# Attention scores contracted over the rank of 64 in two row groups, and the row maximum subtracted before the scores are added

## The chip, the cores and the metric

The kernel runs on one core of a Trainium2 chip. The metric is the device time of one launch in microseconds (us). Five engines work side by side and meet at semaphores: TensorE (PE; its weight loads are shown apart, as PEld), VectorE (DVE), ScalarE (ACT), GpSimd (POOL) and SyncE (SP), which issues most of the DMAs. TensorE multiplies a stationary operand (up to 128 rows by 128 columns, put in place by a LDWEIGHTS) with a moving one, and leaves its result in one of eight PSUM banks of 128 partitions by 512 float32.

## The reference, cut to what matters

32 sequences of 256 positions and 128 features go through two layers. Layer 0 is attention with 16 heads and a mixture of 64 experts with a shared expert, layer 1 is linear attention and a gated three-layer network; a layer norm follows each. The change is in layer 0's attention alone:

```python
DIM, RANK, NHEADS = (128, 64, 16)
xq = jnp.einsum('btd,hrd->bthr', x, Q)
xk = jnp.einsum('bud,hrd->buhr', x, K)
scores = jnp.einsum('bthr,buhr->bthu', xq, xk) / sqrt(dim)
attn = jax.nn.softmax(scores, axis=3)
return jnp.einsum('bthu,bud,hde->bte', attn, x, VO)
```

Q and K of a head are 64 by 128. So the scores can be had in two ways: as (x QᵀK) xᵀ, a contraction over the 128 features with QᵀK folded once for all sequences, or as (x Qᵀ)(x Kᵀ)ᵀ, a contraction over the rank of 64.

## The kernel before, in words

Three sequences are in flight in each turn of the outer loop: `attention` works on sequence a, `mid` (router, shared expert, experts, linear attention) on a-1, `ffn` (the gated network) on a-2. A turn has 18 positions. `interleave` writes them out for every engine: at position 0 the attention's "start", at odd positions "scores" of head pair p, at even ones "values" of pair p, and at 17 "end"; each part of the attention is accompanied by what `mid` and `ffn` have at that position (`between`). There are 8 head pairs p. On TensorE the attention's part comes first and `between` after it; on DVE `between` comes first in both "scores" and "values". So the order on each engine is written out by hand, and the engines wait for each other only at semaphores. The experts run for the first few sequences only, while a flag says that one still has room.

Float32 products of full precision are made of three with rounded halves (`three`): high by high, high by low, low by high. Each operand is therefore held twice, as h (rounded to fp32r) and l (the rest).

Per head pair p the attention does this:

- `y`: Y = x QᵀK for both heads of the pair, 6 matmuls of 256 columns into bank Y (lines 530 to 532). ACT copies it to `yh` (L899), DVE writes the rest to `yl` (L1133). Then Y is free for the pair after.
- `guard`: a rough score, high halves alone, from which DVE takes each query's maximum over the keys. One call per block of 128 queries (tc), 2 matmuls of 256 columns into bank G (L561). DVE's `row_max` (L1139) reduces G's 512 columns to two numbers per query block, with the sign turned (`negm`, bf16). G is free again when it is done, and so the second `guard` of a pair is given a position later than the first.
- `scores`: for each block of 128 keys (uc) 3 matmuls of 512 columns into S[uc]; a bank holds both heads, keys on the partitions (L572 to L574).
- `minus_max`: adds the negated maximum to each bank, as a bf16 product of `negm` spread over 128 columns with the identity: 4 matmuls of 128 columns per bank (L583). It comes behind both banks' scores and is what closes them.
- ACT's exponential of each bank into `Ex` (L913), at "scores", for p = 4 (`LATE`) at "values".
- `weigh`: Ex times V, both heads of pair p-1 in one piece at "values" of p (L616), plain float32, which the chip runs as two instructions per matmul: 16 for a pair. The last column of V is ones, so the denominator comes with it. DVE's `combine` (L1146, L1151) divides and adds.

V comes from `v_piece` (24 matmuls of 512 columns for a sequence) at "start" and in "values" of pair 0. Ahead of everything, 16 matmuls of 64 rows (L541, 32 instructions) fold QᵀK from `q_in` and `k_in`, and ACT and DVE split the result into Ah and Al.

Of the kernel before, what the change touches and what calls it, by code (L numbers as in the profile page):

```python
# [30 lines left out]
P = 128  # L31
# [94 lines left out]
def build(nc, A):  # L126
# [5 lines left out]
    R = A["q"].shape[0]  # L132
# [4 lines left out]
    assert (T, D, H, E, FX, TC, HP, KB) == (256, 128, 16, 64, 96, 2, 8, 4)  # L137
# [3 lines left out]
    with ExitStack() as ctx:  # L141
# [13 lines left out]
        Ah, Al = sb("Ah", [P, H * D], F32R), sb("Al", [P, H * D], F32R)  # L155
# [121 lines left out]
        g_ps, negm_sb = sig("g_ps", 2 * HP), sig("negm_sb", 2 * HP)  # L277
# [36 lines left out]
        small_ld, qk_ld = sig("small_ld"), sig("qk_ld")  # L314
# [3 lines left out]
        a_ps, ah_sb, al_sb = sig("a_ps"), sig("ah_sb"), sig("al_sb")  # L318
        split_hi, split_lo = sig("split_hi"), sig("split_lo")

        q_in = Ex[0:R, :, :, :].rearrange("p a b c -> p (a b c)")
        k_in = FF[0:R, 0:2, :].rearrange("p a b -> p (a b)")
# [18 lines left out]
        def _(sp):  # L341
            sp.dma_start(q_in, A["q"]).then_inc(qk_ld.sem, 16)
            sp.dma_start(k_in, A["k"]).then_inc(qk_ld.sem, 16)
            sp.dma_start(xT_in[:], A["xT"][0]).then_inc(xT_ld.sem, 16)
            sp.dma_start(x_res[:], A["x"][0].rearrange("(c p) d -> p c d", p=P)).then_inc(x_ld.sem, 16)
# [179 lines left out]
        def _(pe):  # L525
# [11 lines left out]
            pe.wait_ge(qk_ld.sem, 32)  # L537
            for n in range(4):
                for j in range(4):
                    h = 4 * n + j  # L540
                    ins = mm((M, F, O[0], O[1])[n][:, j * D:(j + 1) * D], q_in[:, h * D:(h + 1) * D], k_in[:, h * D:(h + 1) * D],  # L541
                             start=True, stop=True)
                ins.then_inc(a_ps.sem, 1)

            def y(a, p):

                wait(pe, yl_sb, a, p)
                if isinstance(a, int) and a == 0 and p % 2 == 0:
                    pe.wait_ge(al_sb.sem, p // 2 + 1)
                for j in range(2):  # L550
                    w = slice((2 * p + j) * D, (2 * p + j + 1) * D)
                    ins = three(Y[:, j * T:(j + 1) * T], Ah[:, w], Al[:, w], xh[:], xl[:])
                ins.then_inc(y_ps.sem, 1)

            def guard(a, p, tc):

                wait(pe, yh_sb, a, p + 1)
                wait(pe, negm_sb, a, 2 * p + tc)
                for j in range(2):
                    c = j * T + tc * P  # L560
                    ins = mm(G[:, j * T:(j + 1) * T], yh[:, p % 2, c:c + P], xh[:], start=True, stop=True)  # L561
                ins.then_inc(g_ps.sem, 1)

            def scores(a, p, uc):

                wait(pe, yl_sb, a, p + 1)
                if p == 0:
                    wait(pe, v_sb, a, 5 + uc)
                else:
                    wait(pe, ex_sb, a, 2 * p + uc - 1)  # L570
# [5 lines left out]
            def minus_max(a, p, uc):  # L576

                if uc == 0:
                    wait(pe, negm_sb, a, 2 * p + 2)
                for j in range(2):  # L580
                    for tc in range(TC):
                        c = j * T + tc * P
                        ins = mm(S[uc][:, c:c + P], negm[:, p % 2, tc, j:j + 1].to_broadcast([P, P]), ident_bf[:],  # L583
# [855 lines left out]
```

## Time and profile before

| | us |
|---|---|
| device time, median of 3 runs | 2315.61 |
| lowest and highest | 2315.4, 2316.78 |
| profiled execution, first to last instruction (span) | 2315.5 |
| profiled execution less the median of the runs | -0.1 |
| one sequence, experts off | 60.33 |
| TensorE busy, whole span | 2246.0 |
| VectorE busy | 1556.8 |
| ScalarE busy | 1381.2 |
| GpSimd busy | 709.6 |

Matmuls overlap: the duration of one runs from its first column to its last result, and the next has begun by then. What a matmul costs TensorE is the distance from its start to the next one's start. In the rows it is read from the start times of the timeline, never from the mean duration.

### The profile page before, as it was taken

To read this page: it belongs to the slowest core of one execution; us is meant where nothing else is said; L and a number is where in the kernel's file an instruction comes from. 1 tells how busy PE (TensorE), PEld (TensorE's weight loads), DVE (VectorE), ACT (ScalarE), POOL (GpSimd) and SP (SyncE) were. 2 spreads that over 40 slices of the span, in tenths; PEclk is the share of its full clock that TensorE was granted. 3 is DMA by queue.
4 is the path that set the end of the run, shared out by engine and by line. 5 is a ranking of instruction groups with operands and counts; after the bars stand their busy time and mean duration, and the time that the engine had idled before them with its cause. 6 is when DMAs were issued, how large, how long until landed. Compare 5 with 4: busy or idle time off the path is not lost.

```text
span 2315.5 us, 55153 instructions
## 1 busy us (share of the span) xinstructions
PE 2246.0 (97%) x17386; PEld 2069.5 (89%) x17387; DVE 1556.8 (67%) x5213; ACT 1381.2 (60%) x2926; POOL 709.6 (31%) x989
## 2 busy tenths in 40 slices
PE   8899999999999999999999999999999999999975
PEld 7798998989999999999999999999999999999974
DVE  5576767677766676666766766666666766776651
ACT  4465656565666666666666666666666666666643
POOL 3142424333232232322223232222332223233223
PEclk9899999999999999999999999999999999999986
DMA  3140403123000000000000000000000000000000
GB/s 105 48 121 21 142 13 111 56 72 98 7 7 7 7 5 7 7 7 7 7 7 7 7 7 7 4 5 7 7 7 7 7 7 7 7 7 7 3 4 5
DMA packets 53732, 56.51 MB, mean 24 GB/s; under 512 B 5841, under 2 KB 51633, under 8 KB 53553
## 3 DMA queue, kind: packets, MB, share of 16 engines
q1 hardware_dynamic: 44464, 43.26, 6.4%
q10 hardware_dynamic: 9216, 12.59, 1.8%
q8 instruction: 30, 0.49, 0.1%
q14 instruction: 22, 0.17, 0.0%
HBM read 51.63 MB, written 4.19 MB: 24 GB/s over the span
## 4 chain that ended last, share of the span: by engine, by line
PE 92%; issue 4%; POOL 2%; DVE 1%; ACT 1%; DMA 0%; POOLq 0%; SPq 0%; DVEq 0%; ACTq 0%
PE O L616 19%; PE G L561 5%; PE S L572 5%; PE F L842 5%; PE S L573 5%; PE S L583 5%; PE S L574 5%; PE F L845 5%; PE M L699 4%; PE Y L530 3%; PE Y L532 3%; PE Y L531 3%; PE S L530 2%; PE S L531 2%; PE S L532 2%
## 5 line engine op out<-in xcount | busy, mean ns | idle before, releaser
L1139 DVE TENSOR_REDUCE negm<-G 128x2 bf16<-128x512 f32 x512 | 351.7, 687 | 288.8 <-PE G L561 283.2
L616 PE MATMUL O<-V,Ex 128*128 128x129 f32 x4096 | 500.5, 275 | 0.1
L616 PEld LDWEIGHTS O<-V,Ex 128*128 128x128 f32 x4096 | 478.8, 192 | 0.3 <-issue 0.3
L913 ACT ACTIVATE Ex<-S 128x512 f32<-128x512 f32 x512 | 277.3, 593 | 196.5 <-PE S L583 195.9
L1151 DVE SCALAR_TENSOR_TENSOR acc<-O,rden,acc 128x128 f32<-128x128 f32 x960 | 292.7, 347 | 17.1
L899 ACT ACTIVATE yh<-Y 128x512 fp32r<-128x512 f32 x256 | 152.3, 595 | 153.2 <-PE Y L532 140.8
L444 POOL TENSOR_TENSOR a2l<-FF,a2h 128x512 fp32r<-128x512 f32 x128 | 162.7, 1283 | 228.5 <-ACT a2h L1078 223.9
L572 PE MATMUL S<-yh,xh 128*128 128x512 f32 x512 | 211.9, 414 | 0.0
L1055 ACT ACTIVATE FF<-F,sh 128x256 f32<-128x256 f32 x248 | 104.0, 471 | 175.4 <-PE F L845 175.0
L561 PE MATMUL G<-xh,yh 128*128 128x256 f32 x1024 | 207.9, 285 | 0.3 <-DVE negm L1139 0.3
L1133 DVE TENSOR_TENSOR yl<-Y,yh 128x512 fp32r<-128x512 f32 x256 | 175.9, 687 | 47.6 <-ACT yh L899 47.6
L573 PE MATMUL S<-yl,xh 128*128 128x512 f32 x512 | 201.7, 394 | 0.0
L574 PE MATMUL S<-yh,xl 128*128 128x512 f32 x512 | 201.0, 393 | 0.0
L561 PEld LDWEIGHTS G<-xh,yh 128*128 128x128 f32 x1024 | 175.8, 189 | 28.1 <-issue 4.0
L444 POOL TENSOR_TENSOR a1l<-FF,a1h 128x256 fp32r<-128x256 f32 x128 | 94.2, 736 | 287.1 <-ACT a1h L1050 287.1
L583 PEld LDWEIGHTS S<-ident_bf,negm 128*128 128x128 bf16 x2048 | 115.0, 98 | 69.2 <-issue 69.2
L444 POOL TENSOR_TENSOR a1l<-wgu_in,a1h 128x384 fp32r<-128x384 f32 x128 | 129.2, 1011 | 150.3 <-ACT a1h L950 150.3
L530 PE MATMUL Y<-xh,Ah 128*128 128x256 f32 x512 | 153.3, 300 | 7.8 <-issue 7.8
L583 PE MATMUL S<-ident_bf,negm 128*128 128x128 bf16 x2048 | 158.8, 220 | 0.0
L532 PE MATMUL Y<-xh,Al 128*128 128x256 f32 x512 | 145.3, 284 | 0.0
L531 PE MATMUL Y<-xl,Ah 128*128 128x256 f32 x512 | 144.9, 283 | 0.0
L438 POOL TENSOR_TENSOR veps<-mv,ln_eps 128x2 f32<-128x2 f32 x128 | 25.2, 197 | 379.7 <-DVE mv L1163 379.7
(275 smaller groups left out, 5771.2 us busy)
## 6 DMA issues: line engine op xcount, KB each, us to landing
wgu_in<-in_wgu SPq DMA_DIRECT2D x128, 192.0 KB, 2.3
wd_in<-in_wd ACTq DMA_DIRECT2D x64, 192.0 KB, 2.5
xT_in<-in_xT SPq DMA_DIRECT2D x32, 128.0 KB, 2.1
x_res<-in_x SPq DMA_DIRECT2D x32, 128.0 KB, 2.1
out<-yout SPq DMA_DIRECT2D x32, 128.0 KB, 1.8
stage_in<-in_h SPq DMA_DIRECT2D x8, 256.0 KB, 3.3
stage_in<-in_vo SPq DMA_DIRECT2D x4, 256.0 KB, 7.0
stage_in<-in_w SPq DMA_DIRECT2D x3, 256.0 KB, 2.7
```

What stands on the lines that cost most here:

```text
L444: nc.gpsimd.tensor_tensor(out, full, hi.bitcast(F32), ALU.subtract).then_inc(done.sem, 1)
L530: mm(out, wh, mh, start=True, stop=False)
L532: return mm(out, wl, mh, start=False, stop=True)
L561: ins = mm(G[:, j * T:(j + 1) * T], yh[:, p % 2, c:c + P], xh[:], start=True, stop=True)
L572: mm(S[uc][:], xh[:, u], yh[:, p % 2, :], start=True, stop=False)
L573: mm(S[uc][:], xh[:, u], yl[:, p % 2, :], start=False, stop=False)
L574: mm(S[uc][:], xl[:, u], yh[:, p % 2, :], start=False, stop=False)
L583: ins = mm(S[uc][:, c:c + P], negm[:, p % 2, tc, j:j + 1].to_broadcast([P, P]), ident_bf[:], start=False, stop=(j == 1 and tc == TC - 1))
L616: ins = mm(O[j][:, tc * T:tc * T + D + 1], Ex[:, p % 2, uc, c:c + P], V[:, uc, h, :], start=(uc == 0), stop=(uc == TC - 1))
L913: act_do(Ex[:, p % 2, uc, :], S[uc][:], ACT.Exp, scale=SCALE).then_inc(ex_sb.sem, 1)
L1139: v.tensor_reduce(negm[:, p % 2, tc, :], G[:].rearrange("p (j u) -> p j u", j=2), AX.X, ALU.max, negate=True).then_inc(negm_sb.sem, 1)
L1151: ins = v.scalar_tensor_tensor(out=acc[:, tc, :], in0=o[:, tc, 0:D], scalar=rden[:, h % 2, tc:tc + 1], in1=(x_res if h == 0 else acc)[:, t ...
```

## The change

Q and K are no longer folded. `qk`, arranged by the host, holds for each pair 128 columns of Q (two heads of 64) and 128 of K, so that `y` (still 6 matmuls of 256 columns) gives the queries of both heads in Y's first 256 columns, and the keys of both in its last 256: head j on partitions 64 j to 64 j + 63. Scores and guard contract over these 64 partitions, the two heads in turn, each on its own half of the array's rows and into its own bank. `Al`, `Ah` and the split of Y keep their sizes.

- `guard` is one call per pair: 4 matmuls of 64 rows and 256 columns, into G for head 0 and into Y for head 1. It therefore waits until Y's rest has been taken (`yl_sb`). Both `row_max` of a pair now stand together, Y's first, and the next `y` waits for that one.
- `minus_max` is the first into S, with `start=True`: 4 bf16 matmuls of 256 columns (two blocks of keys at once). It waits for both maxima of its pair.
- `scores` adds 12 matmuls of 64 rows and 256 columns. S[j] now holds head j, and the last two close the two banks.
- `weigh` is called per head; at "values" it stands ahead of and behind `y`. `combine` on DVE follows the same order, and its special cases are gone.
- `v_piece` 6 and 7 move to "start".
- At the launch, the folding (L541) is gone; x comes first, Q and K in four pieces.

```diff
+            def half(j):
+                return slice(j * R, (j + 1) * R)
             def y(a, p):
-                wait(pe, yl_sb, a, p)
+                if p == 0:
+                    wait(pe, negm_sb, a, 0)
+                elif p == 1:
+                    wait(pe, yl_sb, a, 1)
+                else:
+                    wait(pe, negm_sb, a, 2 * p - 1)
...
+                for n in range(2):
+                    w = slice((2 * p + n) * P, (2 * p + n + 1) * P)
+                    ins = three(Y[:, n * T:(n + 1) * T], Ah[:, w], Al[:, w], xh[:], xl[:])
+                ins.then_inc(y_ps.sem, 1)
+            def guard(a, p):
+                wait(pe, yh_sb, a, p + 1)
+                wait(pe, negm_sb, a, 2 * p)
+                wait(pe, yl_sb, a, 2 if p == 0 else p + 1)
+                for tc in range(TC):
+                    for j in range(2):
+                        ins = mm((G, Y)[j][:, tc * T:(tc + 1) * T], yh[half(j), p % 2, tc * P:(tc + 1) * P],
+                                 yh[half(j), p % 2, T:2 * T], start=(tc == 0), stop=(tc == TC - 1),
+                                 skip_group_check=True)
+                ins.then_inc(g_ps.sem, 1)
+            def minus_max(a, p):
+                wait(pe, negm_sb, a, 2 * p + 2)
                 for j in range(2):
...
+                    if p == 0:
+                        wait(pe, v_sb, a, 5 + j)
+                    else:
+                        wait(pe, ex_sb, a, 2 * p + j - 1)
+                    by_key = S[j][:].rearrange("p (u t) -> p u t", u=TC)
+                    for tc in range(TC):
+                        mm(by_key[:, :, tc * P:(tc + 1) * P], negm[:, p % 2, tc, j:j + 1].to_broadcast([P, P]),
+                           ident_bf[:].unsqueeze(1).to_broadcast([P, TC, P]), start=(tc == 0), stop=False,
+                           skip_group_check=True)
+            def scores(a, p):
                 wait(pe, yl_sb, a, p + 1)
...
-                u = slice(uc * P, (uc + 1) * P)
-                mm(S[uc][:], xh[:, u], yh[:, p % 2, :], start=True, stop=False)
-                mm(S[uc][:], xh[:, u], yl[:, p % 2, :], start=False, stop=False)
-                mm(S[uc][:], xl[:, u], yh[:, p % 2, :], start=False, stop=False)
+                for uc in range(TC):
+                    u = slice(T + uc * P, T + (uc + 1) * P)
+                    for n, (k, q) in enumerate(((yh, yh), (yh, yl), (yl, yh))):
+                        for j in range(2):
+                            last = uc == TC - 1 and n == 2
+                            ins = mm(S[j][:, uc * T:(uc + 1) * T], k[half(j), p % 2, u], q[half(j), p % 2, 0:T],
+                                     start=False, stop=last, skip_group_check=True)
+                            if last:
+                                ins.then_inc(s_ps.sem, 1)
...
                 elif part == "scores":
-                    scores(a, p, 0)
+                    minus_max(a, p)
+                    scores(a, p)
                     if p + 1 < HP:
-                        guard(a, p + 1, 0)
-                    scores(a, p, 1)
-                    minus_max(a, p, 0)
-                    minus_max(a, p, 1)
+                        guard(a, p + 1)
                 elif part == "values":
+                    if p > 0:
+                        weigh(a, 2 * p - 2)
                     if p + 2 < HP:
                         y(a, p + 2)
-                    if p + 1 < HP:
-                        guard(a, p + 1, 1)
...
+                    if p > 0:
+                        weigh(a, 2 * p - 1)
```

DVE's maxima, and what stands at its "values":

```diff
+            def row_max(a, p):
+                wait(dve, g_ps, a, p + 1)
                 wait(dve, s_ps, a, 2 * p - 2)
-                v.tensor_reduce(negm[:, p % 2, tc, :], G[:].rearrange("p (j u) -> p j u", j=2), AX.X, ALU.max,
-                                negate=True).then_inc(negm_sb.sem, 1)
+                for j in (1, 0):
+                    v.tensor_reduce(negm[:, p % 2, :, j], (G, Y)[j][:].rearrange("p (t u) -> p t u", t=TC), AX.X,
+                                    ALU.max, negate=True).then_inc(negm_sb.sem, 1)
...
+                    if p > 0:
+                        combine(a, 2 * p - 2)
+                    if p + 2 < HP:
+                        y_low(a, p + 2)
+                    if p > 0:
+                        combine(a, 2 * p - 1)
```

The first sequence's pair 0 on TensorE, before (buffer numbers kept: S0 and S1 are the two score banks; after an arrow stand the moving and the stationary operand):

```order
L572 MATMUL S0<-yh,xh 128x512
L573 MATMUL S0<-yl,xh 128x512
L574 MATMUL S0<-yh,xl 128x512
L561 MATMUL G<-xh,yh 128x256 x2
L572 MATMUL S1<-yh,xh 128x512
L573 MATMUL S1<-yl,xh 128x512
L574 MATMUL S1<-yh,xl 128x512
L583 MATMUL S0<-ident_bf,negm 128x128 x4
L583 MATMUL S1<-ident_bf,negm 128x128 x4
```

and in the changed kernel:

```order
L579 MATMUL S0<-ident_bf,negm 128x2x128 x2
L579 MATMUL S1<-ident_bf,negm 128x2x128 x2
L591 MATMUL S0<-yh 128x256
L591 MATMUL S1<-yh 128x256
L591 MATMUL S0<-yl,yh 128x256
L591 MATMUL S1<-yl,yh 128x256
...
L564 MATMUL G<-yh 128x256
L564 MATMUL Y<-yh 128x256
L564 MATMUL G<-yh 128x256
L564 MATMUL Y<-yh 128x256
```

The maximum's products have moved from the end of the pair to its head, the two banks take turns, and the whole guard of the next pair stands behind the scores.

On DVE, changed kernel, first sequence, from the end of pair 0's values to the middle of pair 2's:

```order
L1144 TENSOR_REDUCE negm<-Y 128x2
L1144 TENSOR_REDUCE negm<-G 128x2
L1151 RECIPROCAL rden<-O 128x2
L1156 SCALAR_TENSOR_TENSOR acc<-O,rden,x_res 128x128 x2
L1136 TENSOR_TENSOR yl<-Y,yh 128x512
L1151 RECIPROCAL rden<-O 128x2
L1156 SCALAR_TENSOR_TENSOR acc<-O,rden,acc 128x128 x2
L1144 TENSOR_REDUCE negm<-Y 128x2
L1144 TENSOR_REDUCE negm<-G 128x2
```

Both maxima of a pair now follow one upon the other, and the combines enclose the split of Y.

## Rows read from the trace of the kernel before

**Rows 1.** The page's busy times, and its chain by engine.

```profile
PE 2246.0 (97%) x17386; PEld 2069.5 (89%) x17387; DVE 1556.8 (67%) x5213; ACT 1381.2 (60%) x2926; POOL 709.6 (31%) x989
PE 92%; issue 4%; POOL 2%; DVE 1%; ACT 1%; DMA 0%; POOLq 0%; SPq 0%; DVEq 0%; ACTq 0%
```

**Rows 2.** Busy time by stretch: one sequence without experts; columns as named.

```profile
core 0: us, PE busy (x) PEld busy (x) DVE busy (x) ACT busy (x) POOL busy (x), PEclk, DMA share, GB/s
1479.78:1540.11 60.33, 60.33 (x485) 55.61 (x484) 41.69 (x138) 37.35 (x75) 17.57 (x26) 1.00 0.02 7
```

**Rows 3.** Group by form, TensorE's guard: count, busy us, mean ns, idle before.

```profile
L561 PE MATMUL G<-xh,yh 128*128 128x256 f32 x1024 | 207.9, 285 | 0.3 <-DVE negm L1139 0.3
```

**Rows 4.** Timeline of TensorE over pair 3: start us, duration us, what.

```profile
1533.33 0.40 PE L572 MATMUL S<-yh,xh 128*128 128x512 f32 x1
...
1534.04 0.40 PE L561 MATMUL G<-xh,yh 128*128 128x256 f32 x2
...
1534.98 0.62 PE L583 MATMUL S<-ident_bf,negm 128*128 128x128 bf16 x8
1535.41 0.36 PE L530 MATMUL Y<-xh,Ah 128*128 128x256 f32 x1
1535.61 0.28 PE L531 MATMUL Y<-xl,Ah 128*128 128x256 f32 x1
...
1536.20 0.40 PE L561 MATMUL G<-xh,yh 128*128 128x256 f32 x2
1536.44 1.95 PE L616 MATMUL O<-V,Ex 128*128 128x129 f32 x16
1538.14 0.36 PE L842 MATMUL F<-a2h,h2h 128*128 128x256 f32 x1
1538.34 0.28 PE L845 MATMUL F<-a2l,h2h 128*128 128x256 f32 x1
```

**Rows 5.** Timeline of TensorE, short matmuls: 64 columns, four-byte and bf16 weights.

```profile
1513.66 0.61 PE L735 MATMUL M<-rw,x1T 128*128 128x64 f32 x4
1514.08 0.37 PE L817 MATMUL F<-x3h,w1h 128*128 128x256 f32 x1
...
1528.02 0.20 PE L748 MATMUL M<-mask,before 128*128 128x64 bf16 x1
1528.06 0.19 PE L749 MATMUL M<-mask,before 128*128 128x64 bf16 x1
```

**Rows 6.** Timeline of the weight loads (PEld): start, duration, idle before.

```profile
1512.75 0.19 PEld L574 LDWEIGHTS S<-yh,xl 128*128 128x128 f32 x1
```

**Rows 7.** Timeline of the other engines near pairs 0 and 5.

```profile
1509.72 0.60 ACT L899 ACTIVATE yh<-Y 128x512 fp32r<-128x512 f32 x1 [0.36 <-PE Y L532]
1510.35 0.69 DVE L1133 TENSOR_TENSOR yl<-Y,yh 128x512 fp32r<-128x512 f32 x1
1512.71 0.69 DVE L1139 TENSOR_REDUCE negm<-G 128x2 bf16<-128x512 f32 x1 [0.68 <-PE G L561]
1544.52 0.84 ACT L1055 ACTIVATE FF<-F,sh 128x256 f32<-128x256 f32 x2 [1.23 <-PE F L845]
1545.37 1.28 ACT L913 ACT_TABLE_LOAD   x1
1546.67 1.09 ACT L913 ACTIVATE Ex<-S 128x512 f32<-128x512 f32 x2
```

**Rows 8.** Timeline of TensorE at the launch; 64*128 is 64 rows.

```profile
8.52 2.07 PE L541 MATMUL M<-FF,Ex 64*128 64x128 f32 x8 [8.52 <-DMA FF<-in_k]
10.39 1.91 PE L541 MATMUL F<-FF,Ex 64*128 64x128 f32 x8
...
15.64 0.58 PE L530 MATMUL Y<-xh,Ah 128*128 128x256 f32 x1
16.02 0.41 PE L531 MATMUL Y<-xl,Ah 128*128 128x256 f32 x1
16.23 0.41 PE L532 MATMUL Y<-xh,Al 128*128 128x256 f32 x1
```

More of the change, by code:

```diff
@@ L131, in build @@
     FX = KX * P // 4
-    R = A["q"].shape[0]
+    R = A["qk"].shape[1] // (2 * H)
     DH = A["w1"].shape[1]
@@ L313, in build @@
         const_sb, half_sb, ones_sb = sig("const_sb"), sig("half_sb"), sig("ones_sb")
-        small_ld, qk_ld = sig("small_ld"), sig("qk_ld")
+        small_ld = sig("small_ld")
+        qk_ld = [sig(f"qk_ld{i}") for i in range(4)]
         vo_ld = [sig(f"vo_ld{i}") for i in range(4)]
@@ L576, in minus_max @@
[L576 to L583, printed above, removed]
-                                 start=False, stop=(j == 1 and tc == TC - 1))
-                ins.then_inc(s_ps.sem, 1)
+                for n in range(2):
+                    w = slice((2 * p + n) * P, (2 * p + n + 1) * P)
+                    ins = three(Y[:, n * T:(n + 1) * T], Ah[:, w], Al[:, w], xh[:], xl[:])
@@ L602, in v_piece, with weigh @@
                 three((S + O)[n % 4][:], xh[:, u], xl[:, u], VOh[:, w], VOl[:, w]).then_inc(v_ps.sem, 1)
-            def weigh(a, p):
-                wait(pe, ex_sb, a, 2 * p + 2)
+            def weigh(a, h):
+                p, j = h // 2, h % 2
+                wait(pe, ex_sb, a, h + 1)
                 if p == 0:
                     wait(pe, v_sb, a, 8)
-                for j in range(2):
-                    h = 2 * p + j
-                    if h >= 2:
-                        wait(pe, comb, a, h - 1)
-                    for tc in range(TC):
-                        c = j * T + tc * P
-                        for uc in range(TC):
-                            ins = mm(O[j][:, tc * T:tc * T + D + 1], Ex[:, p % 2, uc, c:c + P], V[:, uc, h, :],
-                                     start=(uc == 0), stop=(uc == TC - 1))
-                    ins.then_inc(av_ps.sem, 1)
+                else:
+                    wait(pe, comb, a, h - 1)
+                for tc in range(TC):
+                    for uc in range(TC):
+                        c = uc * T + tc * P
+                        ins = mm(O[j][:, tc * T:tc * T + D + 1], Ex[:, p % 2, j, c:c + P], V[:, uc, h, :],
+                                 start=(uc == 0), stop=(uc == TC - 1))
+                ins.then_inc(av_ps.sem, 1)
             def attention(part, a, p, more, between):
@@ L625, in attention @@
                         v_piece(a, n)
-                    guard(a, 0, 0)
                     y(a, 1)
@@ L909, in exponentials @@
             def exponentials(a, p):
-                for uc in range(TC):
-                    wait(act, s_ps, a, 2 * p + uc + 1)
-                    wait(act, av_ps, a, 2 * p - 2)
-                    act_do(Ex[:, p % 2, uc, :], S[uc][:], ACT.Exp, scale=SCALE).then_inc(ex_sb.sem, 1)
+                for j in range(2):
+                    wait(act, s_ps, a, 2 * p + j + 1)
+                    wait(act, av_ps, a, 2 * p + j - 3)
+                    act_do(Ex[:, p % 2, j, :], S[j][:], ACT.Exp, scale=SCALE).then_inc(ex_sb.sem, 1)
             def attention(part, a, p, more, between):
@@ L921, in attention @@
                     y_high(a, 1)
-                    for n in range(4, 6):
+                    for n in range(4, 8):
                         v_copy(a, n)
```

92 lines of the change are left out of this document (26 added, 66 removed).

## Prediction

> **What bounds the kernel now.** I read the page first: TensorE is busy 97% of the span, VectorE 67%, and 92% of the chain that ended last is TensorE's [rows 1]. Then the stretch of one sequence: in 60.33 us TensorE is busy for 60.33, DVE for 41.69 and ACT for 37.35, and the granted clock is 1.00, the full 2.4 GHz [rows 2]. So at no point of a steady turn does TensorE wait for anyone; even the guard, which shares one bank with DVE's maximum, waited 0.3 us in the whole run [rows 3]. What the change does to the time is therefore first what it does to the sum of TensorE's start-to-start distances, and then whether new waits open in a stream that has none.
>
> The third view is the timeline, for these distances [rows 4]. In pair 3, three score matmuls of 512 columns take 1534.04 - 1533.33 = 0.71 us, so six take 1.41 (0.235 each). Two guard matmuls take 0.24, so four take 0.48 (0.12 each). The eight bf16 matmuls take 0.43. The sixteen of `weigh` take 1.70, 0.106 each. `y` takes 0.79: 0.20 for its first and 0.118 for each of the rest, at the full clock. There are 1024 / 4 = 256 pairs in the launch [rows 3], so scores are 361 us of it, guards 123 and the maximum's products 110.
>
> **The part whose price the trace doesn't show** is two matmuls on different halves of the rows. There are 64-row matmuls at the launch, all on the same rows: 8 of them take 1.87 us, 0.234 each. Behind them 256-column matmuls start 0.21 apart, against 0.118 in the steady turn [rows 4, 8], so all of it runs at about half the later pace, and one of 64 rows is no cheaper than one of 128. Of two halves they say nothing. Two bounds can be read. If the halves work fully side by side, a pair of 256-column matmuls costs what one does, 0.118. If not at all, it costs 0.236. In between lies the weight load. Four matmuls of 64 columns with four-byte weights took 0.42 us, 0.105 each, no less than those of 129 columns (0.106), while matmuls of 64 columns with bf16 weights follow each other at 0.04 [rows 4, 5]. So a four-byte weight load of 128 columns holds up the stream for about 0.106 us, however few columns follow. If the two halves' loads go one after the other, a pair costs 0.212.
>
> I take the full overlap. The operands are disjoint in partitions and banks, the order of the matmuls alternates, and issuing is no limit, since the bf16 rows show a load and a matmul in 0.04 us against 0.059 that would be needed. It is a choice between ends, not a reading, and the second rival below is the other end.
>
> The Trainium skill ("TensorEngine Tiling (Array Packing)", Key Properties) says that different tiles can run both their weight loads and their matmuls in parallel, and would give 0.118; its page "TensorE: Matmul & The Clock Gate" (LDWEIGHTS) says that a load's time depends on its columns and not on its rows, which leaves a load of half the rows as dear as a full one; by that and one load at a time it would be 0.212. The launch's 64-row matmuls agree with the second page on the price of one load. No row here shows either for two halves at once.
>
> **The sum for one pair, and for 256.**
>
> Scores: 12 matmuls of 256 columns in 6 twos of 0.118 are 0.71 us, against 1.41: -0.70, or -179 us. Guard: 2 twos are 0.24 against 0.48: -0.24, or -61 us. The maximum's products: four of 256 bf16 columns instead of eight of 128, at the same columns per us, 0.43 again: 0. At the worst they go at the pace of the four-byte ones, 4 x 0.118 = 0.47, +10 us.
>
> Changing from 128 rows to 64 and back: twice a pair, ahead of the scores and behind the guard. The trace has no such change. The lower bound is what a change of number format costs today: the first fp32r matmul behind plain float32 ones is followed after 0.20 us instead of 0.118, so 0.08 [rows 4]. The change ahead of the scores replaces such a step (behind the bf16 ones there is one already), so two changes cost at least 0.16 - 0.08 = 0.08 a pair, +20 us. The upper bound is that nothing overlaps: the last matmul's results come 0.40 - 0.24 = 0.16 after its turn [rows 4], then a load of 0.19 [rows 6]: 0.35 each, 0.70 - 0.08 = 0.62 a pair, +159 us. I take 0.20 each, which is between a format change and a full stop and nearer to the former: 0.40 a pair, +102 us. No gain is possible here, since nothing is skipped.
>
> The rule "changing the tiling mode drains TensorE" (the Trainium skill, same tiling page, Key Properties) speaks against the change. Taken to its end it is the upper bound: the sum would be 57 us dearer.
>
> `weigh` on both sides of `y`: one more step from plain float32 to fp32r, 0.08, in the 5 pairs that have both, 160 in all: +13 us (0 where it saves one behind the second `weigh`).
>
> Waits. `minus_max` now needs both maxima before any score of its pair is computed. Between the guard's end and it stand two `between`s, `weigh` twice (1.70) and `y` (0.79), over 2.5 us, against two maxima, 1.3 us. That hides it in pairs 1 to 7. Three places are short of cover:
>
> - `y` of pair 2 needs Y's maximum of pair 1, and only the router's 0.42 us lies before it [rows 5], against 0.2 and 0.69 for the maximum [rows 7]: 0.45 us.
> - `guard` of pair 0 writes Y and so waits for `yl` of pair 1: copy 0.60, rest 0.69 and three hops after `y` [rows 7], 1.6 us, against 1.4 of V's products (6 x 0.235): 0.25 us.
> - The exponentials of pair 4 come behind a GELU of 0.84 and a table load of 1.28, and end at 1547.76 [rows 7]; TensorE will be there earlier than today, and the first new product needs the bank: 0.3 us.
>
> That is 1.0 us a sequence, +32 us for 32. Queued behind the waiting matmul is all of TensorE's stream, so nothing hides it. Bounds: 0, if DVE and ACT follow TensorE's gain, and twice as much, 64. DVE's own work doesn't change (same 512 maxima, same splits). At 41.69 us of work in a shortened 57 us turn it is 73% busy, not a bound.
>
> The launch: 32 instructions from 8.52 to 15.64 go [rows 8]. V's splits and the first weights come behind on DVE at the same pace, so of the 7.1 us I count -3; bounds 0 and -7.
>
> Sum: -179 - 61 + 0 + 102 + 13 + 32 - 3 = -96 us. The profiled execution had a span of 2315.5, 0.1 below the median of the runs, so no correction: 2315.5 - 96 = 2219.5, and I say 2219. This case's own range is 2315.5 - 240 + 20 - 7 = 2089 with all lower bounds, and 2315.5 - 240 + 10 + 159 + 13 + 64 = 2321 with all upper ones; 2130 to 2300 holds most of it.
>
> **Rivals.**
>
> Loads one after the other (slower than before). Twelve loads of 0.106 are 1.27 us, so scores gain 0.14; four are 0.42, and the guard gains 0.06: -0.20 a pair, -51 us. The rest stays: +102 + 13 + 32 - 3 = +144. That gives +93, 2408 us; with the lower bounds of the changes and no waits 2285, with the upper 2500. It decides as soon as two changes of rows cost more than 0.20 us a pair. For it: the float32 loads are at their floor already, PEld is busy 55.61 of 60.33 us [rows 2], and a stream of halves needs twice as many loads for the same product. Against it: the halves share no partition.
>
> No overlap at all. 12 x 0.118 = 1.42 us for the scores, 0.47 for the guard: no gain, +144 remain, 2459 us. For it: nothing in the trace shows two matmuls at once. Against: it would make two row groups pointless, and the load floor shows that load and matmul are separate stages at least.
>
> The gain is made and turned into waits. For it: TensorE's stream is in program order, so that every late maximum holds up `weigh` and all the rest behind it, and DVE is at 69% [rows 2]. Against it: the maxima stand right behind `between`, ahead of the combines. It decides where DVE's backlog before the two maxima is over the 1.2 us or so that TensorE's 2.5 us leave. If TensorE waits 0.5 us for `negm` or for Y's maximum in every pair, 128 us come back in place of 32: the sum is 0, 2316 us, give or take 30.
>
> **Chances.** Full overlap as summed 0.58; loads one after the other 0.27; none 0.07; gain turned into waits 0.08. Full overlap is nearly always faster (0.56); of the second case 0.05 lies below the old time, of the last 0.03. "Same" is within 0.2%, 4.6 us, about what a measurement of this kernel tells from no change: 0.04 in all. Faster 0.63, slower 0.33. Two cases of opposite sign hold most of the chance, so the range is wide: 2120 to 2415 leaves out the extremes of the first case below, and about half of the second and the third above, some 0.2. The likeliest case's own range is 2130 to 2300.
>
> **What the profile after will show.** Right: score matmuls in twos that start within some tens of ns, 0.118 from two to two; 0.7 us from the first score to the guard; one sequence in about 57.5 us. The loads' rival shows 64-row loads end to end at 0.106 and scores of 1.27 us. The changes show as the distance from the last `negm` product to the first score beyond its own 0.107, and from the last guard matmul to the next. Waits show as idle time of TensorE with DVE's `negm` as releaser at `y` and at `minus_max`; today there is none. The prediction is wrong if the scores of a pair take over 1 us, if a change of rows costs over 0.35, or if TensorE idles over 2 us a sequence.

## The result, and the profile after

| | before | after |
|---|---|---|
| device time, median, us | 2315.72 (4 runs) | 2288.99 (4 runs) |
| lowest and highest | 2315.4, 2316.78 | 2286.46, 2291.53 |
| ratio, 95% interval | | 0.9884 [0.987, 0.9898] |
| profiled execution, span | 2315.5 | 2284.7 |
| one sequence, experts off | 60.33 | 59.63 |

The change gains 26.7 us, 1.2%, where 96 were forecast. The time is in the range and on the right side; the size is little over a quarter of the one predicted. The page of the changed kernel answers to [rows 1]:

```profile
PE 2139.8 (94%) x17867; PEld 1929.9 (84%) x17867; DVE 1570.6 (69%) x5213; ACT 1388.9 (61%) x2926; POOL 710.0 (31%) x989
PE 72%; ACT 11%; issue 6%; POOL 6%; DVE 5%; DMA 0%; ACTq 0%; POOLq 0%; SPq 0%; DVEq 0%
```

TensorE's busy time fell by 106 us, and it now stands still for 145 us (2284.7 - 2139.8) instead of 70. The chain that ended last is TensorE for 72% of the span and no longer for 92%. The work went, and waits came in its place. The same is seen in the window of one steady sequence, which answers to [rows 2]; the second row is one of two sequences, of 26, that took longer:

```profile
1491.08:1550.71 59.63, 57.17 (x500) 51.41 (x498) 42.14 (x137) 37.57 (x76) 17.55 (x26) 1.00 0.02 7
1064.66:1125.79 61.13, 58.68 (x500) 52.58 (x499) 42.11 (x138) 37.62 (x75) 17.55 (x27) 0.97 0.02 6
```

In 59.63 us TensorE is busy for 57.17, so 2.46 us of each sequence are idle; before, busy and length were both 60.33. What TensorE waits for, as sums over the whole run (us in total, times, longest us):

```profile
PE F L822 <- DVE FF L1338: 42.9, 31, 1.4
PE F L859 <- POOL a2l L445: 17.5, 33, 2.9
PE Y L531 <- POOL a1l L445: 15.6, 5, 4.1
PE O L624 <- issue: 13.5, 28, 1.6
```

The third of these was there before, at 14.2, and 5.1 of the second. All but the third come to 74 us, and none waits for the attention. L822 and L859 are products of the gated network, on the sequence two behind, and L624 behind "issue" is `weigh` after the read of the experts' flag. The wait that the prediction and its fourth rival spoke of, for `negm`, comes to 1.0 us in the whole run.

The timeline of TensorE from pair 0 to position 2 shows both sides, the overlap and the largest wait (start us, duration us, what; it answers to [rows 4]):

```profile
1491.08 0.60 PE L579 MATMUL S<-ident_bf,negm 128*128 128x256 bf16 x4
1491.61 0.39 PE L591 MATMUL S<-yh 64*128 64x256 f32 x2
1491.83 0.28 PE L591 MATMUL S<-yl,yh 64*128 64x256 f32 x2
...
1492.31 0.28 PE L591 MATMUL S<-yh,yl 64*128 64x256 f32 x2
1492.43 0.28 PE L564 MATMUL G<-yh 64*128 64x256 f32 x1
1492.43 0.28 PE L564 MATMUL Y<-yh 64*128 64x256 f32 x1
...
1493.85 0.28 PE L823 MATMUL F<-x3l,w2h 128*128 128x256 f32 x1
...
1494.57 0.28 PE L533 MATMUL Y<-xh,Al 128*128 128x256 f32 x1
1496.25 0.39 PE L822 MATMUL F<-x3h,w1h 128*128 128x256 f32 x1 [1.41 <-DVE FF L1338]
```

The twelve scores go in six twos, 0.12 us apart, and the first guard follows 0.82 after the first score, against 1.41 for six of 512 columns before. The loads keep up:

```profile
1491.61 0.19 PEld L591 LDWEIGHTS S<-yh 64*128 64x128 f32 x2 [0.21 <-issue]
1491.71 0.19 PEld L591 LDWEIGHTS S<-yl,yh 64*128 64x128 f32 x2
1491.83 0.19 PEld L591 LDWEIGHTS S<-yh,yl 64*128 64x128 f32 x2
```

Two loads of 64 rows start every 0.12 us, where four-byte loads of 128 rows in the kernel before came to one in 0.105 at best [rows 5]. The 0.21 of idle time ahead of the first two belongs to the change from 128 rows to 64: in the experiment with full rows, below, the loads have none there.

Then the wait. The gated network makes its product in two halves. After the first (to 1493.85), ACT takes `fth` from F, DVE makes `ft` and FF, and only then may TensorE write F again at 1496.25. DVE's own timeline shows where it was:

```profile
1493.48 0.68 DVE L1144 TENSOR_REDUCE negm<-G 128x2 bf16<-128x512 f32 x1
1494.07 0.35 DVE L1253 MAX8 top<-M 128x8 f32<-128x64 f32 x2
...
1495.26 0.41 DVE L1336 SCALAR_TENSOR_TENSOR ft<-fth,F 128x256 f32<-128x256 f32 x1
1495.71 0.48 DVE L1338 SCALAR_TENSOR_TENSOR FF<-F,s12half,ft 128x256 f32<-128x256 f32 x1
```

The router's choice of experts stands between the maxima and `ft` and takes 1.2 us, although `fth` was ready at about 1494.6. Before, the order on DVE was the same, and it did no harm. Timelines of the kernel before, same place, DVE and then TensorE:

```profile
1514.38 0.36 DVE L1255 MAX8 top<-M 128x8 f32<-128x64 f32 x2 [0.97 <-PE M L735]
...
1516.03 0.48 DVE L1340 SCALAR_TENSOR_TENSOR FF<-F,s12half,ft 128x256 f32<-128x256 f32 x1
```

```profile
1515.36 0.40 PE L561 MATMUL G<-xh,yh 128*128 128x256 f32 x2
...
1516.99 0.28 PE L817 MATMUL F<-x3h,w1h 128*128 128x256 f32 x1
```

Between the two halves stood `y` (0.72), the second guard (0.24) and V's pieces 6 and 7 (1.40); DVE's FF began at 1516.03, took 0.48, and was done 0.5 us before TensorE came to need it. The change took the guard and both pieces away from there and left `y` alone. That is 1.64 us of cover, less the 0.5 that it had to spare: 1.1 us. Most of the rest of the wait comes from DVE, where both maxima of a pair now stand right ahead of the router's choice: it starts 0.67 us after the network's first product (1493.40 to 1494.07), and before 0.30 (1514.08 to 1514.38).

At the launch the first `y` starts at 6.39 in place of 15.64 [rows 8], and waits there for the rest of x:

```profile
6.39 0.55 PE L531 MATMUL Y<-xh,Ah 128*128 128x256 f32 x1 [6.39 <-DVE xl L1124]
```

One steady sequence, before and after. The waits are worked out from the starts of all of TensorE's matmuls in the two windows (each distance less the usual one of its kind); the first row is what they leave of 59.63 - 60.33:

| us in one sequence | predicted | measured |
|---|---|---|
| the array's own work: scores, guard, maximum's products, changes of rows, `y` between | -3.9 | -4.1 |
| waits at the three places that were foreseen | +1.0 | +0.5 |
| ahead of the network's first product at position 2, cause open | 0 | +0.2 |
| DVE's FF, ahead of the network's second product | 0 | +1.57 |
| POOL's a2l, ahead of the third layer | 0 | +0.60 |
| the flag, behind the guard of pair 4 | 0 | +0.50 |
| sum | -2.9 | -0.7 |

### The profile page after: what moved, and what is told of

Same layout as the page of the kernel before. It is cut to its first block, busy times and chain, and to the rows that moved or that the text cites. A ratio compares the mean times of both kernels' runs of the same rounds, so it can differ in the third digit from the quotient of the medians.

```text
span 2284.7 us, 55859 instructions
## 1 busy us (share of the span) xinstructions
PE 2139.8 (94%) x17867; PEld 1929.9 (84%) x17867; DVE 1570.6 (69%) x5213; ACT 1388.9 (61%) x2926; POOL 710.0 (31%) x989
## 4 chain that ended last, share of the span: by engine, by line
PE 72%; ACT 11%; issue 6%; POOL 6%; DVE 5%; DMA 0%; ACTq 0%; POOLq 0%; SPq 0%; DVEq 0%
PE O L624 15%; PE S L591 7%; PE F L847 5%; PE F L850 5%; PE M L704 4%; POOL a2l L445 4%; PE S L579 4%; ACT Ex L918 3%; PE S L531 2%; PE Y L531 2%; PE S L532 2%; PE S L533 2%; PE Y L532 2%; PE Y L533 2%; PE O L531 2%
## 5 line engine op out<-in xcount | busy, mean ns | idle before, releaser
L624 PE MATMUL O<-V,Ex 128*128 128x129 f32 x4096 | 533.5, 277 | 13.6 <-issue 13.5
L624 PEld LDWEIGHTS O<-V,Ex 128*128 128x128 f32 x4096 | 491.5, 191 | 23.8 <-issue 18.7
L1144 DVE TENSOR_REDUCE negm<-Y 128x2 bf16<-128x512 f32 x256 | 177.1, 692 | 244.6 <-PE Y L564 239.5
L1144 DVE TENSOR_REDUCE negm<-G 128x2 bf16<-128x512 f32 x256 | 174.6, 682 | 0.0
L591 PE MATMUL S<-yh 64*128 64x256 f32 x1024 | 171.2, 331 | 0.0
L579 PE MATMUL S<-ident_bf,negm 128*128 128x256 bf16 x1024 | 158.2, 276 | 0.0
L591 PE MATMUL S<-yh,yl 64*128 64x256 f32 x1024 | 144.8, 280 | 0.0
L591 PE MATMUL S<-yl,yh 64*128 64x256 f32 x1024 | 144.7, 279 | 0.0
L1151 DVE RECIPROCAL rden<-O 128x2 f32<-128x2 f32 x512 | 82.1, 160 | 89.2 <-PE O L624 84.7
L591 PEld LDWEIGHTS S<-yh 64*128 64x128 f32 x1024 | 96.7, 186 | 54.3 <-issue 54.3
```

The costliest lines, as they stand in the source:

```text
L579: mm(by_key[:, :, tc * P:(tc + 1) * P], negm[:, p % 2, tc, j:j + 1].to_broadcast([P, P]), ident_bf[:].unsqueeze(1).to_broadcast([P, TC, P] ...
L591: ins = mm(S[j][:, uc * T:(uc + 1) * T], k[half(j), p % 2, u], q[half(j), p % 2, 0:T], start=False, stop=last, skip_group_check=True)
L624: ins = mm(O[j][:, tc * T:tc * T + D + 1], Ex[:, p % 2, j, c:c + P], V[:, uc, h, :], start=(uc == 0), stop=(uc == TC - 1))
L1144: v.tensor_reduce(negm[:, p % 2, :, j], (G, Y)[j][:].rearrange("p (t u) -> p t u", t=TC), AX.X, ALU.max, negate=True).then_inc(negm_sb.sem, 1)
```

## The experiments

The first four ran on one chip with a common median of before of 2315.79 us, the next four with 2317.35, the last two with 2315.76. Ratios are against these. "Sequence" is the distance from one sequence's first product of V to the next one's, experts off.

### Is it the two halves?

`half` of the changed kernel, so that both heads use the same rows, or all of them:

```diff
             def half(j):
-                return slice(j * R, (j + 1) * R)
+                return slice(0, R)        # e1_same_half
+                return slice(0, P)        # e2_full_rows
```

> Both heads on the same half of the rows (head 1 reads head 0's rows, so its output is head 0's): same instructions, same number of changes between 128 and 64 rows, but no two halves. Theory (the halves run side by side, which hides 6 of 12 score matmuls and 2 of 4 guard matmuls at 0.118 each): the scores of a pair take 1.5 us instead of 0.82, the guard 0.24 more, so a sequence is 6 to 7.5 us longer, less about 1.5 us of waits that the longer stream covers: near 65 us a sequence, 2450 us in all. Rival (the gain came from somewhere else, the order of the work): within 10 us of the changed kernel.

> Scores and guard contract over all 128 rows (both heads summed, so the scores are not the reference's): the same instructions as with both heads on one half, but no change of rows. Against that one it gives the price of the changes. Theory (entering costs 0.09 before and 0.02 more behind than a change of format, leaving 0.09 and 0.02: 0.2 to 0.28 a pair): 50 to 70 us less than with one half. Rival 1 (full drain, 0.35 each): 160 us less. Rival 2 (a change costs no more than one of format): 20 us less.

Measured: one half for both, 2444.84 us, 1.0549 [1.0531, 1.0568]; full rows, 2335.36 us, 1.007 [1.0044, 1.0095]. Pair 0 with one half, timeline of TensorE:

```profile
1496.61 0.60 PE L579 MATMUL S<-ident_bf,negm 128*128 128x256 bf16 x4
1497.14 0.50 PE L591 MATMUL S<-yh 64*128 64x256 f32 x2
...
1498.67 0.28 PE L564 MATMUL G<-yh 64*128 64x256 f32 x1
```

and with all rows:

```profile
1503.17 0.60 PE L579 MATMUL S<-ident_bf,negm 128*128 128x256 bf16 x4
1503.53 0.48 PE L591 MATMUL S<-yh 128*128 128x256 f32 x2
...
1505.40 0.28 PE L564 MATMUL Y<-yh 128*128 128x256 f32 x1
1505.52 0.55 PE L740 MATMUL M<-rw,x1T 128*128 128x64 f32 x4
```

On one half the scores take 1.53 us a pair instead of 0.82, and the guard's matmuls start 0.12 apart one by one. Without the two halves there is no gain: with one half for both, the same kernel is 5.5% slower than before and 156 us slower than the change (some 31 of it by the clock in the profiled execution, below).

Between the two experiments lies the price of changing the number of rows, since the matmuls are the same in number and columns. The sequences without a fall of the clock (below) are 66.08 and 62.75 us, 3.3 apart, or 0.42 for each of eight pairs. But that difference isn't the price alone: the first has a wait for DVE's `coef` (0.26 us of idle time, 0.52 by the start times) that the second hasn't, and the second has 0.37 more at other places. Summed from the start times around each pair, where neither waits, the changes cost 0.38 a pair, 3.0 a sequence, and 0.19 more stand behind the guard of pair 0 at "start": 3.2 a sequence, 102 us over 32. In the timelines one sees where it lies. The four products of the maximum start 0.11 apart; from the first of them to the first score it is 0.53 with a change of rows behind them (1496.61 to 1497.14, and 1491.08 to 1491.61 in the changed kernel) and 0.36 without (1503.17 to 1503.53), so 0.17 lies there. From the last guard matmul to the next it is 0.21 with and 0.12 without, so 0.09. The step from that next matmul to the one behind it takes 0.10 more, and 0.02 lie among the scores. The expectation for the full rows had 0.2 to 0.28 a pair and so 50 to 70 us; the medians are 110 us apart. It had 0.02 for the step behind the next matmul. In the two profiled executions, which are 99 us apart, falls of the clock account for about 5 of it.

The Trainium skill says that a change of the tiling mode, here of the number of rows, drains TensorE ("TensorEngine Tiling (Array Packing)", Key Properties). Taken as a full stop with nothing overlapped, that was 0.62 us a pair by the prediction's upper bound; 0.38 were measured, so the stop is there but is shorter than this bound.

### Do the waits come from the order on DVE and POOL?

Theory: the places in DVE's and POOL's programs that were covered before are uncovered now, and are mended by order alone, with TensorE's program untouched. Rival: DVE and POOL are too busy, and waits move elsewhere. The set of positions at which the network's part comes ahead of `mid` is given per engine:

```diff
-            pipeline(dve, attention, mid, ffn, NB)
+            pipeline(dve, attention, mid, ffn, NB, (2, 5, 13))      # e3: network ahead of router at 2
-            pipeline(pool, attention, mid, ffn, NB)
+            pipeline(pool, attention, mid, ffn, NB, (5, 12, 13))    # e4: as well; a2l ahead of qf
```

> The changed kernel, with VectorE alone taking the network's product ahead of the router's at position 2. TensorE's order is the same. Theory (TensorE's 1.4 us idle in each sequence before the second product of w1, w2 is DVE's two maxima and the router's 1.2 us ahead of the gate product): the wait falls from 1.4 to about 0.2 us, a sequence is 58.4 us instead of 59.63, and with it go the two short drops of the clock: -35 us, 2254. Rival (the next releaser takes its place: the router's mask comes 0.9 us later, and the shared expert waits for it): under 10 us gained.

> As the one before, and GpSimd alone takes the low half of the last hidden layer ahead of qf at position 12. Theory (the 0.6 us that TensorE waits in each sequence within the w3 products is GpSimd's 0.73 for qf ahead of them): 0.6 us a sequence less, -17 us beside the one before. Rival (qf, now 2.5 us later, is what the linear attention's product waits for): no gain or a loss.

Measured: with DVE's order 2272.14 us, 0.9812 [0.9796, 0.9829], sequence 59.17; with both 2248.29 us, 0.971 [0.9694, 0.9726], sequence 58.40. The largest waits with DVE's order alone:

```profile
PE F L822 <- DVE FF L1338: 25.5, 31, 0.8
PE F L859 <- POOL a2l L445: 17.2, 32, 2.9
```

and with both orders:

```profile
PE F L822 <- DVE FF L1338: 25.6, 31, 0.8
PE Y L531 <- POOL a1l L445: 16.5, 6, 4.1
```

The wait for a2l is gone with POOL's order: it was POOL's product qf, 0.73 us, that stood ahead of it. The order on POOL brought 23.9 us, where 17 were expected. The wait for FF shrank from 1.41 to 0.83 only, about half of the fall that was expected, and DVE's order brought 16.9 us of the 35. Where the rest of the wait comes from is seen in the timelines of that kernel, ACT and then DVE:

```profile
1484.07 0.48 ACT L1070 ACTIVATE fth<-F,s1half 128x256 f32<-128x256 f32 x1 [0.40 <-PE F L823]
```

```profile
1484.57 0.42 DVE L1336 SCALAR_TENSOR_TENSOR ft<-fth,F 128x256 f32<-128x256 f32 x1 [0.54 <-ACT fth L1070]
```

DVE now waits for ACT itself. From the last product of the first half to the first of the second it is 1.5 us at least, through ACT and two steps of DVE, and TensorE has only `y`, 0.7 us, to put into it. DVE's order has nothing left to give here; more work of TensorE in between would cover it.

### Is it the change, or would the orders have helped before?

The same two orders put on the kernel before.

> The kernel before, with the same two orders mended on VectorE and GpSimd. Theory (there TensorE never waits, so these orders cost nothing): within 4 us of the kernel before. Rival (the two orders are gains of their own, and the changed kernel with them should be compared with this one): 20 us or more less.

Measured: 2321.16 us, 1.0018 [1.0009, 1.0028], sequence 60.38 against 60.33. So the orders give nothing where TensorE never waited (they cost 3.8 us, within the 4 that were expected): the 40.7 us that they bring to the changed kernel (2288.99 - 2248.29) are waits that the change opened.

### The missing cover on TensorE

`v_piece` 7, with ACT's copy of it, goes back to the values of pair 0; base is the kernel with both orders.

```diff
-                    for n in range(6, 8):
-                        v_piece(a, n)
+                    v_piece(a, 6)
...
+                        if p == 0:
+                            v_piece(a, 7)
```

> On the same base: V's last product back behind y at values of pair 0 (0.70 us), as the kernel before had both. Theory (TensorE idles 0.8 us there because only y, 0.7 us, stands between the first and the second w1, w2 product, whose round trip over ACT and DVE is 1.5 us; the two V products that stood there were moved to the start): the idle time goes, and 0.3 to 0.4 us come back at the first negm product, whose maxima lose that cover: net -0.3 to -0.4 us a sequence, -10 us. Rival: the whole wait moves to the maxima, 0.

Measured: 2233.06 us, 0.9643 [0.9627, 0.9659], sequence 57.90, 0.50 less than with the orders alone. The wait of TensorE that is new in this kernel:

```profile
PE S L579 <- ACT V L912: 6.3, 28, 0.2
```

The wait for FF has left the list: three more matmuls, 0.70 us, now stand in it, and the distance ahead of the network's second product is 0.27 over its usual one. A small new wait has come, where the first product into S waits for ACT's copy of a piece of V, 0.2 us in 28 turns. So 0.70 of cover brings 0.50, and the time falls by 15.2 us. The maxima, which the expectation feared for, are not what this product waits for. Both pieces put back were not tried. Of the versions tried that hold for every input, this is the fastest.

### The flag

In these inputs the experts run for four sequences. The experiment leaves out TensorE's read of the flag, and its branch to the experts, for the sequences behind those; base again is the kernel with both orders, and its result holds for these inputs only.

```diff
+            def late_mid(b, pos):
+                if pos == 7:
+                    pe.sem_inc(rgu_ps.sem, E)
+                    pe.sem_inc(rT_ps.sem, rT_ps.per)
+                    pe.sem_inc(rd_ps.sem, rd_ps.per)
+                else:
+                    mid(b, pos)
```

> On the same base: TensorE alone doesn't read the flag of the experts from sequence 4 on (it is 0 there); the others do as before. Theory (TensorE's sequencer takes 1.5 us for the flag, and less than that is queued in the array ahead of it since scores and guard got shorter; 0.5 us are exposed in each sequence): 0.5 us a sequence less, 27 sequences, -13 us. Rival (the gap is weigh waiting for DVE or ACT): 0.

Measured: 2232.85 us, 0.9645 [0.9629, 0.9661], sequence 57.98, 0.42 less. TensorE behind the guard of pair 4, first in the changed kernel and then without the flag:

```profile
1513.08 0.28 PE L564 MATMUL G<-yh 64*128 64x256 f32 x1
1513.79 1.13 PE L624 MATMUL O<-V,Ex 128*128 128x129 f32 x8 [0.44 <-issue]
```

```profile
1482.49 0.28 PE L569 MATMUL G<-yh 64*128 64x256 f32 x1
1482.70 1.16 PE L629 MATMUL O<-V,Ex 128*128 128x129 f32 x8
```

0.71 us become 0.21. TensorE's sequencer needs about 1.5 us for the read, the branch and the semaphores. In the kernel before its records show it at this from 1533.12 to 1534.5, while the array had scores, guard and the maximum's products queued up to 1535.41 [rows 4]. In the changed kernel it is at it from 1512.16 to 1513.73, and the last guard matmul's turn is over at about 1513.2. The work that had covered the sequencer was made shorter, and 0.5 us of the sequencer came out. The experiment also shortens the last part of the run by 3.7 us (139.5 against 143.2 from the last sequence's first product of V to the end), where the flag was read too.

### All of it

Both orders, V's piece and no flag.

> All that helped together: both orders, V's last product back, and TensorE without the flag from sequence 4 on (which holds for these inputs only). Theory (the waits are apart in time, so they add): 58.40 - 0.50 - 0.42 = 57.5 us a sequence, 2218. Rival (what is won at one wait is given back at the next): 57.9 or more, 2230 or more.

Measured: 2220.83 us, 0.9588 [0.9575, 0.9601], sequence 57.49. One steady sequence with the orders alone, and with all four:

```profile
1468.00:1526.40 58.40, 57.01 (x500) 51.45 (x498) 41.16 (x137) 37.47 (x76) 17.53 (x26) 1.00 0.02 7
```

```profile
1400.00:1457.49 57.49, 56.99 (x500) 51.22 (x499) 41.17 (x138) 37.41 (x76) 17.56 (x26) 1.00 0.03 7
```

TensorE's busy time is the same, 57.0 us, and was 57.2 in the changed kernel; the idle 2.46 us are down to 0.50. The two mends take 0.50 and 0.42 apart and 0.91 together, so the waits add up independently. With them nearly gone the time is 2220.83, close to the 2219 of the forecast, which had 1.0 us of waits a sequence; by the start times about 1.2 are left here (57.49 - 60.33 + 4.1). But this kernel is not the one that was forecast: it reads no flag.

### `y` between the two weighs

The prediction put 13 us on the position of `y`, for one more step of number format in each of five pairs. Base: both orders.

```diff
                     if p > 0:
                         weigh(a, 2 * p - 2)
+                        weigh(a, 2 * p - 1)
                     if p + 2 < HP:
                         y(a, p + 2)
-                    if p > 0:
-                        weigh(a, 2 * p - 1)
```

On DVE the order is `combine`, `combine`, `y_low` accordingly.

> On the kernel with both orders mended (2248): at values, both heads' weigh first, then y, and DVE's combines and split in the same order. Theory (y between the two heads' weigh costs one more step from float32 to fp32r of 0.08 and one back, in 5 pairs): 0.4 to 0.8 us a sequence less, -10 to -20 us, unless y's copy and rest (1.5 us) come too late for the guard; rival: the guard of each pair then waits, where the stretch behind y is under 1.5 us, and 2 us a sequence are lost, +50 us.

Measured: 2254.41 us, 0.9735 [0.9719, 0.9752], sequence 58.48: 6 us slower than its base and not faster, by 0.1 us a sequence. The steps of format that it saves are worth 0.08 each [rows 4], 0.4 a sequence, but new waits take more. The largest of them:

```profile
PE F L846 <- DVE FF L1336: 8.8, 32, 1.7
```

This wait (L842 and L847 there) had 3.3 us, two times, in the kernel before and in the change; here it comes up in every turn, 0.2 us each, for DVE comes later to the FF that the products of L846 multiply. So what the place of `y` costs by itself was not isolated; the place that the change chose is at least no worse.

### Does the alternation matter?

The same matmuls, head 0's six first and then head 1's, in the changed kernel:

```diff
-                for uc in range(TC):
-                    for n, (k, q) in enumerate(...):
-                        for j in range(2):
+                for j in range(2):
+                    for uc in range(TC):
+                        for n, (k, q) in enumerate(...):
```

> The changed kernel, with the six score matmuls of head 0 first and then the six of head 1, in place of turns. Theory (matmuls start in program order, so two halves overlap only where neighbours in the order lie on different halves): scores take 1.4 to 1.5 us a pair in place of 0.82, the sequence 4 to 5 us longer less what waits cover, 2289 + 100 to 150. Rival (TensorE takes matmuls out of order when the halves differ): 2289.

Measured: 2342.77 us, 1.0118 [1.0103, 1.0133], sequence 61.25: 54 us slower than the change, where 100 to 150 were expected. Timeline of TensorE, pair 0:

```profile
1590.03 0.38 PE L591 MATMUL S<-yh 64*128 64x256 f32 x1
...
1590.37 0.28 PE L591 MATMUL S<-yh,yl 64*128 64x256 f32 x1
1590.38 0.39 PE L591 MATMUL S<-yh 64*128 64x256 f32 x2
...
1590.85 0.28 PE L564 MATMUL G<-yh 64*128 64x256 f32 x1
1590.96 0.28 PE L591 MATMUL S<-yl,yh 64*128 64x256 f32 x1
...
1591.08 0.28 PE L591 MATMUL S<-yh,yl 64*128 64x256 f32 x1
1591.20 0.40 PE L564 MATMUL Y<-yh 64*128 64x256 f32 x2
```

The scores reach from 1590.03 to 1591.20, 1.17 us, between the 0.82 of full overlap and 1.5 of none. Head 1's first matmul starts at 1590.38, behind three of head 0's, though six stand ahead of it in the program; and two guards (G, head 0's half) start ahead of the last two scores of head 1, which stand before them. So each half keeps its own order, and in these rows one half runs some three matmuls ahead of the program's order. From the first score to the last guard matmul it is 1.29 us here, 0.94 in turns and 1.90 on one half for both. The alternation is needed for the whole gain, but about two thirds of it come without (in the times, 102 of 156 us).

## Why the prediction was right or wrong, point by point

- **The bound.** Right: TensorE's start-to-start distances set the time before, and 26 steady sequences brought 15.1 of the 30.8 us between the two profiled executions.
- **Two halves side by side at 0.118.** Right, and by a wide margin: loads and matmuls in twos, 0.12 apart. The rows of the change refute the rival of loads one after the other and that of no overlap, and one half for both costs 156 us more. The prediction called it a choice between ends and not a reading: no row of before could settle it, so that it came out is in part luck.
- **Scores and guard, -240.** Right: five of six twos of scores take 0.12, the first 0.22. Of that surplus of 0.10, 0.08 are the step of number format, which was there before (0.20 with full rows), and 0.02 the change of rows.
- **Changes of rows, 0.40 a pair.** Right in size: 0.38 a pair, and 3.2 us a sequence with the guard of pair 0, for 3.2. In part this is luck: both bounds take off the 0.08 of the step of format that goes, and the chosen 0.20 each doesn't. With it the term would have been 0.32, or 82 us. And the guard of pair 0 was not counted.
- **The maximum's products at the same 0.43.** Right: four of 256 columns, 0.11 apart.
- **`y` between the weighs, +13.** Not resolved. In the start-to-start sums `y` is dearer by 0.21 us a sequence and `weigh` cheaper by 0.2.
- **The waits, 1.0 us a sequence, +32. This is the step that failed.** Measured: 3.4 us, some 108 us over 32 sequences, 76 more than predicted, and more than the 64 of its upper bound. Of the three places that it named, one was exact (the guard of pair 0: 0.28 for 0.25), one right in its cause but later in the stream (the late exponentials of pair 4 delay `yl`, and the guard of pair 6 waits 0.22 for it, for 0.3), and one was nearly free: before `y` of pair 2 stand not only the router's matmuls but also four products of the network, which [rows 5] show, so there was no wait for Y's maximum. What it missed are 2.67 us in three places that have nothing to do with the attention's own buffers, and the 0.2 whose cause is open. The search went over the waits that the change adds, and not over those of other work, which were met with little to spare: 0.5 us at L817, with DVE's FF; 0.27 at the third layer (POOL's second a2l is done at 1495.50, and the product that waits for it starts at 1495.77); 0.8 behind the flag (the sequencer is done at 1534.6, the array at 1535.41). Where the prediction counted the removal of 0.7 and 0.24 us a pair as pure gain, these were also the cover for others' round trips. With V's pieces 6 and 7, whose move it priced at nothing, 1.4 us of cover left the place where the longest of these trips runs.
- **The launch, -3.** It brought 6.1, near its bound of 7; the sum had 3 too little here.
- **The fourth rival**, gain turned into waits, at 2316 give or take 30, holds the measured time; but its mechanism, a wait for the maxima in every pair, isn't what happened: `negm` is good for 1.0 us in all.
- **What would show it wrong.** "If TensorE idles over 2 us a sequence" is the one sign that came: 2.46.

Summed for the profiled executions, from the distances between sequences: launch -6.1, the five sequences ahead of the steady ones (four of them with experts) -7.3, the 26 steady ones -15.1 (which is -18.1 from 60.33 to 59.63, and +3.0 for two with a slower clock), the rest at the end -2.4: all of the 30.8 us, within rounding.

Shown by experiment: the overlap, the price of the row changes, DVE's and POOL's order, V's piece, the flag. Left open: why the first five sequences gained 7.3 us, 4.8 of it in the second, and a gap of 0.22 us ahead of the network's first product at position 2.

## What to carry to other kernels

Before work is taken out of the engine that sets the time, list for each wait of the others, in the stretch that gets shorter, how much spare time it has in the trace; each with less than the gain in that stretch becomes a wait, whichever part of the program it belongs to. A move of work that looks free should be priced by what it covered where it stood. When such waits have opened, reorder the engines that are late first: here that was worth 40.7 us on top of the 26.7 that the change gained alone, and nothing without the change.

## What the runs showed of the hardware that was not expected

**Starts out of program order.** With the two heads in blocks, matmuls on one half of the rows start before earlier ones of the program on the other half (1590.85 before 1590.96, above). The Trainium skill ("TensorE: Matmul & The Clock Gate", Part 3: Packing small matmuls) says that matmuls keep the program's order in start and end; the recorded starts here don't, and the measurement decides. Ends are modelled in the profile, so no row shows their order.

**A short stop can cost the clock.** In two of 26 steady sequences of the changed kernel the 1.41 us of idle time at position 2 was followed by slow matmuls. Windows of such a sequence (columns as in [rows 2]):

```profile
1076.00:1077.00 1.00, 0.00 (x0) 0.00 (x0) 0.93 (x4) 0.97 (x3) 0.00 (x0) 1.00 0.00 0
...
1078.00:1080.00 2.00, 2.00 (x13) 1.37 (x13) 0.91 (x2) 0.78 (x2) 0.68 (x1) 0.50 0.00 0
...
1081.00:1082.00 1.00, 1.00 (x11) 0.89 (x8) 0.68 (x2) 1.00 (x2) 0.00 (x0) 1.00 0.00 0
```

The granted clock is 0.50 of full speed, which is 1.2 GHz, behind 1.41 us without a matmul, and is at 2.4 GHz again from 1081 on. Twos of scores are 0.21 apart in it instead of 0.12, and the sequence takes 61.13 us instead of 59.63. With one half for both heads, where the wait is 1.59 us, ten of 26 sequences have such a stretch, and one with it takes 69.15 us instead of 66.08. With full rows and 1.66 us it is 17 of 26, with the heads in blocks and 1.60 us it is three; in the kernel with DVE's order mended, where the wait is 0.83 us, it is none. So a wait of 1.4 to 1.7 us costs, in some sequences, another 1.5 to 3 us, and its length alone does not decide in which: at 1.6 us it was three in one kernel and ten in another. What decides was not found. It may be part of why the changed kernel's runs spread over 5.1 us and those of before over 1.4; this was not tried by itself.
